# Attention on one core: outputs of two steps packed into one tile of 128 rows, output product and addition at every second step

## The edit

A new tile `out_pair` holds the outputs of two steps without the padding: after each step's normalisation four transfers, one for each head, copy 16 rows each from `out_n` to the lower or the upper 64 rows of `out_pair`. The `PROJ` tasks stand only in even steps (and after step 15); each waits for the transfers of its step and multiplies all 128 rows with output weights that are no longer padded. The order of units has now one string for even and one for odd steps: in the even one the first three `PROJ` tasks come later than before, in the odd one the four "t" are taken out. The numbering of the tasks (`present`, `task`, `before_max`) follows, as does each caller.

```diff
+        out_pair = sb("out_pair", [P, T])
...
-        ORDER_OF_STEP = ("bbbbatbbaatbbabtaavabbbaabbbavaabtababbavabbababbavaabbtbabb"
-                         "avbatbbbavaabtbaavbbvabbabvbbtbbbvetbbbeeveveee")
-        EARLY = ORDER_OF_STEP.count("e")
+        ORDER_OF_STEP = ("bbbbatbbaatbbabtaavabbbaabbbavaabtababbavabbababbavaabbbabbavbatbbbavaabtbaavbbvtabbabvbbtbbbvetbbbeeveveee",
+                         "bbbbatbbaatbbabtaavabbbaabbbavaabtababbavabbababbavaabbbabbavbabbbavaabbaavbbvabbabvbbbbbvetbbbeeveveee")
+        EARLY = ORDER_OF_STEP[0].count("e")
...
+        s_pack = sem("out_packed")
+
+        def present(it, par):
+
+            return [k for k in ORDER if not (k in BEFORE and (par or (isinstance(it, int) and it == 0)))
+                    and not (isinstance(it, int) and it == STEPS - 1 and k == MAXT)
+                    and not (isinstance(it, int) and it == STEPS and k not in BEFORE)]
...
+            def pack(it):
+
+                at = (it - 1) % 2 * GH * DH
+                sp.wait_ge(s_on, 2 * it)
+                if it % 2 and it > 1:
+                    sp.wait_ge(s_fill, task(it - 1, PROJ3, 0) + 1)
+                for h in range(GH):
+                    sp.dma_start(out_pair[at + h * DH:at + (h + 1) * DH, :], out_n[2 * DH * h:2 * DH * h + DH, :]).then_inc(s_pack, 16)
+
             def step(it, par):
                 if it:
                     denominators(it)
+                    pack(it)
                 if it + 2 < STEPS:
 
-                    sp.wait_ge(s_used, task(it, EXPM1) + 1)
+                    sp.wait_ge(s_used, task(it, EXPM1, par) + 1)
...
             denominators(STEPS)
+            pack(STEPS)
...
                 if half == 0:
                     pool.wait_ge(s_invw, 16 * GH * it)
+                    if not (isinstance(it, int) and it == 1):
+                        pool.wait_ge(s_pack, 16 * GH * (it - 1))
                 pool.tensor_tensor(out_n[:, c], out_sum[:, c], inv_wide[:, c], ALU.mult).then_inc(s_on, 1)
...
-                        pe.wait_ge(s_on, 2 * (it - 1) + 1 + p // 2)
-                        g = (it - 1) % HG
+                        pe.wait_ge(s_pack, 16 * GH * it)
+                        g = (it - 1) % HG // 2
                         bank = last_out[p] if it is STEPS else misc
                         for a in range(2):
                             i = 2 * p + a
-                            mm = pe.matmul(bank[:, a * D:(a + 1) * D], out_n[:, i * P:(i + 1) * P],
+                            mm = pe.matmul(bank[:, a * D:(a + 1) * D], out_pair[:, i * P:(i + 1) * P],
                                            w["wo"][:, bass.ds(g, 1), :].rearrange("p a d -> p (a d)"), start=True, stop=True)
...
-    wo = np.zeros((HG, GH, 2 * DH, D), np.float32)
-    wo[:, :, 0:DH] = a["L0_attn_Wo"].reshape(HG, GH, DH, D)
-    g["at_wo"] = np.ascontiguousarray(wo.reshape(HG, P, D).transpose(1, 0, 2))
+    g["at_wo"] = rows(a["L0_attn_Wo"])
```

More of the change, by code:

```diff
@@ L1476, in attention, with task, before_max, plan @@
         s_on = sem("out_normalised")
[L1478 to L1485, removed]
-            if isinstance(it, int):
[L1488 to L1495, removed]
+        s_pack = sem("out_packed")
[3 more added lines that the diff above has]
+                    and not (isinstance(it, int) and it == STEPS and k not in BEFORE)]
+        def task(it, k, par):
+            if isinstance(it, int):
+                first = sum(len(present(n, n % 2)) for n in range(it))
+            else:
+                first = (len(ORDER) - 2) * it - (2 if par else 4)
+            return 1 + first + present(it, par).index(k)
+        def before_max(it, par):
+            return 0 if isinstance(it, int) and it == 0 else task(it - 1, MAXT, 1 - par)
+        def plan(par):
             units = {"b": iter((j, u) for j in range(BT) for u in range(len(B_UNITS[j]))),
@@ L1499, in plan @@
                      "v": iter((j, half, half == 1) for j in range(BT) for half in range(lo_half(j), 2)),
-                     "t": iter(ORDER)}
-            return [(what, next(units[what])) for what in ORDER_OF_STEP]
+                     "t": iter(ORDER if par == 0 else [k for k in ORDER if k not in BEFORE])}
+            return [(what, next(units[what])) for what in ORDER_OF_STEP[par]]
         def lo_half(j):
@@ L1527, in max_rows @@
             def max_rows(it, par):
-                sp.wait_ge(s_used, before_max(it) + 1)
+                sp.wait_ge(s_used, before_max(it, par) + 1)
                 for j in range(M_ROWS):
@@ L1569, in _, with masked_part @@
             denominators(STEPS)
+            pack(STEPS)
         @block.gpsimd
         def _(pool):
-            def masked_part(it):
-                pool.wait_ge(s_used, task(it, VS0) + 1)
+            def masked_part(it, par):
+                pool.wait_ge(s_used, task(it, VS0, par) + 1)
                 if not (isinstance(it, int) and it == 0):
@@ L1597, in normalise, with step @@
                     pool.wait_ge(s_invw, 16 * GH * it)
+                    if not (isinstance(it, int) and it == 1):
+                        pool.wait_ge(s_pack, 16 * GH * (it - 1))
                 pool.tensor_tensor(out_n[:, c], out_sum[:, c], inv_wide[:, c], ALU.mult).then_inc(s_on, 1)
-            def step(it, first=False):
+            def step(it, par, first=False):
                 if not first:
@@ L1608, in step @@
                     if j == 3:
-                        masked_part(it)
+                        masked_part(it, par)
             pool.memset(masked_out[:, T - 1:T], 0.0).then_inc(s_ones, 1)
@@ L1615, in _ @@
             pool.wait_ge(s_ones, 3)
-            step(0, first=True)
-            step(1)
+            step(0, 0, first=True)
+            step(1, 1)
             with pool.Fori(1, STEPS // 2) as pair:
                 it = pair * 2
-                step(it)
-                step(it + 1)
+                step(it, 0)
+                step(it + 1, 1)
             sum_up(STEPS - 1)
@@ L1635, in exp_unit, with keep_max @@
                                ACT.Exp, scale=float(T) ** -0.5).then_inc(s_exp, 1)
-            def keep_max(it):
-                act.wait_ge(s_fill, before_max(it) + 1)
+            def keep_max(it, par):
+                act.wait_ge(s_fill, before_max(it, par) + 1)
                 if not (isinstance(it, int) and it == 0):
@@ L1642, in keep_max, with task_of_act @@
                 act.activation(m_rows[:, :], misc_bf, ACT.Copy).then_inc(s_used, 1)
-            def task_of_act(it, k):
-                if k in present(it):
+            def task_of_act(it, par, k):
+                if k in present(it, par):
                     if k in (EXPM0, EXPM1):
                         c = (k == EXPM1) * HALF
-                        act.wait_ge(s_fill, task(it, k) + 1)
+                        act.wait_ge(s_fill, task(it, k, par) + 1)
                         if k == EXPM0 and not (isinstance(it, int) and it == 0):
@@ L1667, in task_of_act @@
                     if k == MAXT:
-                        keep_max(it + 1)
+                        keep_max(it + 1, 1 - par)
             def keep_out(it):
@@ L1678, in keep_out, with step @@
                 last.then_inc(s_raw, 1)
-            def step(it, first=False):
+            def step(it, par, first=False):
                 if not first:
                     keep_out(it - 1)
-                for what, u in plan():
+                for what, u in plan(par):
                     if what == "b":
@@ L1686, in step @@
                     if what == "t":
-                        task_of_act(it, u)
+                        task_of_act(it, par, u)
             act.sem_inc(s_exp, 3)
-            keep_max(0)
-            step(0, first=True)
-            step(1)
+            keep_max(0, 0)
+            step(0, 0, first=True)
+            step(1, 1)
             with act.Fori(1, STEPS // 2 - 1) as pair:
                 it = pair * 2
[L1695 to L1698, removed]
+                step(it, 0)
+                step(it + 1, 1)
+            step(STEPS - 2, 0)
+            step(STEPS - 1, 1)
             keep_out(STEPS - 1)
@@ L1727, in invert, with task_of_dve @@
                 dve.reciprocal(inv[:, :], den[:, :]).then_inc(s_inv, 1)
-            def task_of_dve(it, k):
-                if k in present(it):
+            def task_of_dve(it, par, k):
+                if k in present(it, par):
                     if k in (PROJ0, PROJ1, PROJ2, PROJ3):
-                        dve.wait_ge(s_fill, task(it, k) + 1)
+                        dve.wait_ge(s_fill, task(it, k, par) + 1)
                         p = [PROJ0, PROJ1, PROJ2, PROJ3].index(k)
@@ L1737, in task_of_dve, with step @@
                         dve.tensor_tensor(where, bank[:, :].rearrange("p (a d) -> p a d", a=2), where, ALU.add).then_inc(s_used, 1)
-            def step(it, first=False, ahead=2):
-                for what, u in plan():
+            def step(it, par, first=False, ahead=2):
+                for what, u in plan(par):
```

(30 more changed lines are left out.)

## What the kernel has to compute

```python
def _L0_attn_ref(x, Wq, Wk, Wv, Wo):
    HEADS = 16
    B, T, _ = x.shape
    H = HEADS
    Dh = Wq.shape[1] // H                     # 16
    q = (x @ Wq).reshape(B, T, H, Dh)
    k = (x @ Wk).reshape(B, T, H, Dh)
    v = (x @ Wv).reshape(B, T, H, Dh)
    scores = jnp.einsum('bthd,bshd->bhts', q, k)
    mask = jnp.tril(jnp.ones((T, T), dtype=scores.dtype))
    scores = scores * mask
    attn = jax.nn.softmax(scores / T ** 0.5, axis=-1)
    out = jnp.einsum('bhts,bshd->bthd', attn, v).reshape(B, T, H * Dh)
    return out @ Wo
...
x = x + _L0_attn_ref(_layernorm(x, axis=-1), L0_attn_Wq, L0_attn_Wk, L0_attn_Wv, L0_attn_Wo)
```

## Where the time went without the edit

| what | value |
|---|---|
| time, median of 3 runs | 2858.35 us (2853.58 to 2860.28) |
| the profiled execution: its time, its span | 2856.54 us, 2854.8 us |
| PE (TensorE matmul) busy | 2562.2 us, 90% of the span |
| DVE (VectorE) busy | 2045.1 us, 72% |
| ACT (ScalarE) busy | 1414.4 us, 50% |
| POOL (GpSimd) busy | 771.1 us, 27% |
| attention steps, first output product to last | 625.9 us to 1183.8 us of the span |

### One profiled run, no edit

The page is one execution under the profiler, slowest core; times in us unless marked ns, Lnnn a source line. Parts: engine busy times, 40 slices in busy tenths (PEclk is TensorE's granted clock), DMA queues, the critical chain, the costliest instruction groups (busy, mean ns, idle before and its releaser), DMA issues. The chain is left out here.

```text
span 2854.8 us, 42851 instructions
## 1 busy us (share of the span) xinstructions
PE 2562.2 (90%) x12732; PEld 1637.2 (57%) x12732; DVE 2045.1 (72%) x4099; ACT 1414.4 (50%) x2627; POOL 771.1 (27%) x732
## 2 busy tenths in 40 slices
PE   6999988699999999599999899996888878789999
PEld 5888865244444444388888677773332322257776
DVE  5666658677777776266665777866899998967786
ACT  3233223166666666323322666754455555366665
POOL 1011000123333333210100212204666767621220
PEclk9999999699999999799999799997888988889999
DMA  4212115523323322031121111101112221111221
GB/s 162 67 45 74 57 61 192 130 50 77 75 66 75 76 71 51 23 114 63 49 67 45 49 41 60 60 30 62 60 60 69 69 64 60 37 60 48 64 74 52
DMA packets 146939, 193.32 MB, mean 68 GB/s; under 512 B 22848, under 2 KB 85248, under 8 KB 146560
## 3 DMA queue, kind: packets, MB, share of 16 engines
q1 hardware_dynamic: 146816, 191.84, 22.6%
HBM read 164.88 MB, written 26.51 MB: 67 GB/s over the span
## 5 line engine op out<-in xcount | busy, mean ns | idle before, releaser
L1706 DVE TENSOR_REDUCE a_max_of<-a_a 128x1 f32<-128x512 f32 (+3 forms) x608 | 382.8, 659 | 137.0 <-PE a_a L1785 81.8
L1634 ACT ACTIVATE a_probs<-a_b 128x512 f32<-128x512 f32 (+3 forms) x768 | 334.8, 499 | 144.8 <-PE a_b L1797 112.8
L2150 POOL TENSOR_TENSOR a_hc<-a_h,a_c_ring 128x512 f32<-128x512 f32 x256 | 324.7, 1275 | 84.0 <-DVE a_h L2076 74.6
L773 DVE SCALAR_TENSOR_TENSOR a_hid<-a_u,a_gelu_b,a_gate_bc 128x512 f32<-128x512 f32 x320 | 236.7, 744 | 121.9 <-ACT a_u L969 97.3
L376 ACT ACTIVATE a_silu<-a_x 128x512 f32<-128x512 f32 x160 | 95.4, 597 | 454.8 <-PE a_x L466 454.8
L2311 PE MATMUL a_y<-a_hc,w_ident 128*128 128x512 f32 x512 | 313.8, 715 | 6.9 <-POOL a_hc L2150 6.1
L2215 ACT ACTIVATE a_decay<-a_delta,a_a_neg 128x512 f32<-128x512 f32 x256 | 182.9, 720 | 221.5 <-DVE a_h L2076 214.7
L233 DVE TENSOR_TENSOR a_prod<-a_silu,a_x 128x512 f32<-128x512 f32 x160 | 110.0, 687 | 233.3 <-PE a_x L472 226.4
L969 ACT ACTIVATE a_u<-a_u,w_f_b 128x512 f32<-128x512 f32 x336 | 220.1, 656 | 104.8 <-PE a_u L1074 103.3
L1781 PE MATMUL a_a<-a_k_stack,a_q_stack 96*128 96x512 bf16 (+3 forms) x768 | 235.0, 345 | 35.1 <-DMA a_k_stack<-qk_parts 20.3
L1797 PE MATMUL a_b<-a_q_stack,a_k_stack 99*128 99x512 bf16 (+3 forms) x768 | 197.7, 332 | 11.3 <-ACT a_probs L1634 7.3
(11 more groups left out here) (252 smaller groups left out, 6009.6 us busy)
## 6 DMA issues: line engine op xcount, KB each, us to landing
a_gate_bc<-gate_rows SPq DMA_DIRECT2D x288, 256.0 KB, 4.5
a_c_ring<-c_rows SPq DMA_DIRECT2D x128, 256.0 KB, 3.1
qk_parts<-a1i_parts SPq DMA_DIRECT2D x96, 128.0 KB
v_rows<-a1i_v_pad SPq DMA_DIRECT2D x8, 1024.0 KB, 5.7
a_v_group<-v_rows SPq DMA_DIRECT2D x16, 512.0 KB, 4.6
a_inv_wide<-den_rows SPq DMA_DIRECT2D x64, 128.0 KB, 2.6
a_q_stack<-qk_parts SPq DMA_DIRECT2D x32, 192.0 KB, 3.0
a_k_stack<-qk_parts SPq DMA_DIRECT2D x96, 64.0 KB, 3.0
```

The lines of the kernel that those rows point to most:

```text
L773: dve.scalar_tensor_tensor(out=out, in0=act_out, scalar=gelu_b1[:, u:u + 1], in1=gate_bc[:, e, :], op0=ALU.subtract, op1=ALU.mult).then_in ...
L1634: act.activation(probs[:, j % 2, h, lo:hi], b_ps[:, n % 3, lo % HALF:(hi - 1) % HALF + 1], ACT.Exp, scale=float(T) ** -0.5).then_inc(s_exp, 1)
L1706: dve.tensor_reduce(max_of[:, lo // HALF, heads[0]:heads[-1] + 1, i], a_ps[:, n % 2, 0:len(heads) * (hi - lo)].rearrange("p (h k) -> p h k ...
L2150: pool.tensor_tensor(hc[:, s % 4, :], h[:, s % 4, :], c_ring[:, i % RING, :], ALU.mult).then_inc(s_hc, 1)
```

## A guess before measuring

TensorE was taken to set the time in attention steps, busy 36.58 and 36.96 us of 38 us windows. Gain 28 us, less 14 for even-step stalls and 5 at the end, about 9 us less: 2849.5 us, range 2838 to 2861.

## Measured

Slower: a run takes 0.89% more time than it did.

The changed kernel takes 2883.23 us (median of 4 runs, 2878.77 to 2888.33) against 2859.12 us before: 1.0089 of the time, 95% interval 1.0066 to 1.0112. It is slower by 24 us, outside the predicted range and on the other side of no change.

A forecast was written before the change was run, and what follows sets the result against it.

The forecast's parts named there:

- The wait was foreseen: Even steps, first output product: TensorE stalls some 2.4 us for the packed tile, there 3.8 us after normalisation ends.
- The step that failed: Seven even steps: each stalls some 2.4 us, 0.4 us of it absorbed by present idle time, costing 14 us.
- The second step that failed: Eight odd steps without four output tasks: 3.6 us gained in seven, 2.5 us in the last, 28 us less.
- The end: After the last step: nothing hides the transfers before the last product, which starts later, 5 us more.
- A way to a loss: Odd steps give only 2 us, held by row maxima; even stalls reach 3 us: 2868 us; chance of slower 0.15.

## Looking back

### Why the prediction was wrong

**The main cause.** In every second step of the attention (the "even" ones; a step is counted from one sum of GpSimd to the next) the output product now waits for the tile into which four transfers pack the outputs of two steps, and these start only when GpSimd has normalised the outputs. No other matmul ran meanwhile: TensorE waited 2.3 to 2.5 us in each of seven even steps (17.5 us), and behind five of the seven waits its granted clock fell from 1.00 to 0.50. With that wait alone taken away, all transfers kept and half of the heads left out of the product, the kernel took 2856.1 us instead of 2883.2: the wait with what hangs on it costs 27 us, more than the whole loss of 24. Moving the products later in the step, with nothing left out, brought 2862.1 us.

**The wait was foreseen, at 2.4 us; it measured 2.5, by luck.** Two errors cancel in that. The forecast put the packed tile 3.8 us behind the end of the normalisation, worked out from four transfers of twice the size that took 4.07 us; it came 4.55 us behind it, because the smaller transfers landed only a little sooner (2.3 us instead of 2.6) and issuing the four took longer (2.44 us instead of 1.71). And PE came to the product 2.0 us after the normalisation, not 1.4.

**The step that failed: an even step was to lose its wait less 0.4 us absorbed by idle time, 14 us in seven steps.** They lost 34.2 us. Nothing was absorbed: an even step that kept its clock grew from 37.7 to 40.7 us, 3.0 for a wait of 2.5. And the sum had no term for the clock, since every step of the kernel before ran at 1.00, the last two aside. After the change five of seven waits were followed by a fall to 0.50 for some 3 us, which makes the stretch from the normalisation to the next step 25.55 us instead of 23.92. One step lost its clock at its start as well, from 723 us of the span on, where PE waited 1.07 us for the row maxima, and took 4.7 us more up to its normalisation. By parts: 17.5 us of waiting, 5 x 1.63 = 8.2 us of clock behind it, 4.7 us at that one step's start (0.7 of them its longer wait for the maxima), and 3.8 us left, which no run takes apart; the new order of the units may be in it (without the wait the stretch from normalisation to the next step was, in the seven steps together, 2.4 us longer than before). With the clock kept at 1.00 by filling the waits with idle work the kernel took 2876.0 us, 7 us less than the changed kernel. The 95% intervals of the two, each against the kernel before, overlap a little (1.0050 to 1.0084 and 1.0066 to 1.0112), but the profiled steps agree: the seven even ones took 289.0 us instead of 296.6, though filling their starts cost some 0.7 us each. So the clock is worth at least those 7 us; the wait is the larger part.

The Trainium skill, TensorE: Matmul & The Clock Gate, section "HAM oscillation — how this bites in real kernels", describes a matmul loop whose wait for a transfer in every round lowers the clock each time. The trace agrees in kind: five of the seven waits here were followed by 1.2 GHz. It is not every round here, two of seven kept 2.4 GHz. The Trainium skill, TensorE: Matmul & The Clock Gate, section "Terms", puts the loss at the throttled time multiplied by one less the clock's share. The trace agrees: behind one wait three windows of 2 us have clocks of 0.81, 0.50 and 0.84, which is 2 x (0.19 + 0.50 + 0.16) = 1.7 us lost, and the stretch is 1.63 us longer than where the clock stayed up.

**The second step that failed: the four output tasks taken out of each odd step were to give 3.6 us in seven of them, 28 us in all eight.** The measured gain is 1.8 us in most of them and 13.3 us in all. The forecast counted 4.1 us of work for the four and took off 0.5 us, as PE would wait more often for the row maxima and the exponentials; that term was too small. From start to start the four had taken 3.6 us in an odd step (0.92, 0.97, 0.86 and 0.86), and they did leave TensorE (251 matmul records instead of 267), but its busy time fell by only 2.6 us and its idle time rose from 1.0 to 1.9 us in a step of 35.6: part of the tasks' time had filled gaps in which TensorE otherwise waits. With the exponentials of odd steps halved the step fell by another 1.0 us, with the maxima halved by 1.3 us (one execution each): once the tasks are gone, ScalarE and VectorE both pace it. PE was busy for 96 to 97% of the windows from which the forecast was made, with neighbours close behind it in each short stretch.

**The end was right in size.** 5 us were forecast for the last product, 5.8 were measured; nothing hides the four transfers there.

**A way to a loss was named** with two conditions, odd steps that give only 2 us and stalls of 3 us in even steps, which made 2868 us, 10 more than before. Both sizes came near (1.8 us, and 3.0 us in an even step that kept its clock, of which 2.5 are the stall). The profiled loss is 17 us larger than those 10, and about 12 of the 17 are the clock's falls, which this way lacked too; and it had the row maxima alone hold PE in odd steps, where halving the exponentials shortened the step as well.

**What stays open.** The falls at the start of some even steps (one in the changed kernel, three without the wait, two with later products, one where the filling was too long, two with the exponentials and two with the maxima of odd steps halved) come in some steps and not in others that look the same. In the kernel before, none of the first fourteen steps shows one, though PE was busy there for the same 0.71, 0.61 and 0.74 us of the three around the border as where a changed kernel lost its clock. That the odd steps with less work in front bring them about is only argued, and no run took these falls out alone.

### What to carry to other kernels

Work taken off the busiest engine is worth what the next engines leave: look at which waits end just behind it in that stretch before counting its durations as gained. A short wait put into an engine that was busy almost without a break cost its length and a little more here (an even step at full clock took 40.7 us with the wait of 2.5 us and 38.0 without it), and where the clock fell behind it 1.6 us on top; give a transfer whose result such an engine needs as much lead as issuing it and landing it take (4.5 us for four small ones here), by a later place in the order. Read the granted clock step by step, and not only over the span: some steps here lost it at a border that looks like one that kept it.

### What the runs showed of the hardware that was not expected

- An idle stretch of TensorE of 2.5 us was enough, in five of seven cases in the changed kernel, for the granted clock to fall from 1.00 to 0.50. Its length alone does not decide: a wait of 2.53 us was followed by a fall in the changed kernel, and with the maxima of odd steps halved waits of 2.53 us were not.
- Where the products stand later in the step and that wait is gone, a step border with PE busy for 0.71, 0.61 and 0.74 us of three was followed by a fall to 0.50; in the kernel before, borders with the same figures were not.
- A copy of 16 rows of 4 KB (64 KB) from SBUF to SBUF takes SyncE 0.59 us to issue, against 0.42 us for the spreading of one row from DRAM to 32 partitions (128 KB), and lands after 2.3 us against 2.6.
- Filling a wait of TensorE with multiplications of constants kept the clock at 1.00 in all of the filled steps when they were made to fit the wait, and the rest of the step then ran as in the undisturbed one (23.91 us against 23.92).
